# Attention scaled in place in PSUM, output residuals moved to VectorE, and an F gate placed in O's bank

### Which function is being tuned?

```python
h = jnp.maximum(_layernorm(x), 0.0)
q, k, v = split_heads(h @ W)                       # 4 heads of 32
scores = einsum('bhid,bhjd->bhij', q, k) / np.sqrt(HEAD_DIM) + mask
x = x + einsum('bhij,bhjd->bhid', softmax(scores), v)

h = jnp.maximum(_layernorm(x), 0.0)
h = relu(einsum('ts,bsh->bth', adj, h @ Wg0 + bg0))
h = relu(einsum('ts,bsh->bth', adj, h @ Wg1 + bg1))
for p in range(1, MAX_SKIP + 1):                   # MAX_SKIP = 4
    nw = Tv // p
    wins = h[:, :nw * p, :].reshape(Bv * nw, p, Hd)
    last = _lstm_last(Wih[p-1], Whh[p-1], bih[p-1], bhh[p-1], wins)
    h = h.at[:, arange(nw) * p + (p - 1), :].set(last)
x = x + h
# one LSTM step: g = x_t @ Wih.T + h @ Whh.T + bias; i, f, gg, o = split(g)
#   c = sigmoid(f) * c + sigmoid(i) * tanh(gg);  h = sigmoid(o) * tanh(c)
```

### What was edited?

The scaled attention is written back over its PSUM bank and the residual addition reads it there. The output residuals, which GpSimd did in two operations each, become one operation each on VectorE, put between the cell and the state of a step, or at the end; the stores of tokens 0 to 2 wait for the last of three, and the last stores go out group 1 first. Second steps of p = 3 and 4 keep F's sums beside O's, so all four token products come early. ScalarE computes three gates of the last item ahead of the tanh of the item before it. GpSimd's bias work waits for the last of the first normalizations. At p = 1, group 1's second item no longer has a gate computed ahead of the tanh before it.

```diff
@@ -42,6 +42,8 @@
                     self.place[gate] = (2 * b0 // nb, n * self.w) if fits else (2 * b0 // nb + 1, 0)
                 elif fits:
                     self.place[gate] = (F, n * self.w)
+        if t == 1 and p > 2:
+            self.place[F] = (O, self.w)
         self.first, self.last = t == 0, t == p - 1
         self.final = p == MAX_SKIP and self.last
 
@@ -141,7 +143,6 @@
         sum_64 = sb("sum_64", [P, HEADS * PB, N // 2])
         sum_32 = sb("sum_32", [P, HEADS * PB, N // 4])
         sum_16 = by_group("sum_16", [P, 2, HEADS * PB, N // 8])
-        att = by_group("att", [P, GB, HEADS, HD])
         shift_2 = sb("shift_2", [P, GROUPS, GB])
         neg_mean = sb("neg_mean", [P, GROUPS, GB])
         warm_bf = sb("warm_bf", [P, BANK], BF16)
@@ -166,8 +167,8 @@
         h2 = sb("h2", [P, SLOTS, WMAX])
         Q, WIN = MAX_SKIP, N // MAX_SKIP
 
-        half_h, out_sb = (T.rearrange("p a c n -> p (a c n)")[:, 0:N * B].rearrange(
-            "p (g q w b) -> p g q w b", g=GROUPS, q=Q, b=GB) for T in (prob[1], prob[0]))
+        out_sb = prob[0].rearrange("p a c n -> p (a c n)")[:, 0:N * B].rearrange(
+            "p (g q w b) -> p g q w b", g=GROUPS, q=Q, b=GB)
 
         ps = ctx.enter_context(nc.psum_tensor("ps", [P, 8, BANK], F32))
         PRE_T, PRE_Q, PRE_K, PRE_V = 4, 5, 6, 7
@@ -216,7 +217,7 @@
         gate_sums, gate_acts, cell_terms, cells, tanhs, h2_ready = (
             sem(n) for n in ("gate_sums", "gate_acts", "cell_terms", "cells", "tanhs", "h2_ready"))
         x2T_done, x2T_ready = ([sem(f"x2T{g}_{what}") for g in range(GROUPS)] for what in ("done", "ready"))
-        halved, out_stored = sem("halved"), sem("out_stored")
+        out_stored = sem("out_stored")
         out_early, out_last = ([sem(f"out{g}_{part}") for g in range(GROUPS)] for part in ("early", "last"))
 
         block = ctx.enter_context(nc.Block())
@@ -295,9 +296,9 @@
             sp.dma_start(W_lstm[:, 0], WihT).then_inc(lstm_w_loaded[0], 16)
             sp.dma_start(W_lstm[:, 1, 1:MAX_SKIP], WhhT[:, 1:MAX_SKIP]).then_inc(lstm_w_loaded[1], 16)
             for g in range(GROUPS):
-                sp.wait_ge(out_early[g], 1)
+                sp.wait_ge(out_early[g], Q - 1)
                 sp.dma_start(out[:, g, 0:Q - 1], out_sb[:, g, 0:Q - 1]).then_inc(out_stored, 16)
-            for g in range(GROUPS):
+            for g in reversed(range(GROUPS)):
                 sp.wait_ge(out_last[g], 1)
                 sp.dma_start(out[:, g, Q - 1], out_sb[:, g, Q - 1]).then_inc(out_stored, 16)
             sp.wait_ge(out_stored, 16 * 2 * GROUPS)
@@ -347,6 +348,7 @@
                 g_.tensor_tensor(W_lo[:, p], W_lstm[:, 0, p], W_hi[:, p].bitcast(F32), ALU.subtract)\
                     .then_inc(w_ready, 1)
 
+            pool.wait_ge(xn_ready, 4)
             pool.wait_ge(bias_loaded, 16)
             g_.tensor_tensor(bias[:], lstm_b_sb[:, 0], lstm_b_sb[:, 1], ALU.add).then_inc(bias_summed, 1)
             end = slice(2 * PART, ROWS)
@@ -393,21 +395,6 @@
                 g_.tensor_tensor(as_tokens(odd_lo[g], odd), tokens(odd), as_tokens(odd_hi[g], odd).bitcast(F32),
                                  ALU.subtract).then_inc(odd_ready, 1)
 
-
-            def add_residual(g, q, n):
-                g_.tensor_scalar(half_h[:, g, q], quarter(g, q), 0.5, 1.0, ALU.mult, ALU.mult).then_inc(halved, 1)
-                pool.wait_ge(halved, n)
-                return g_.tensor_tensor(out_sb[:, g, q], half_h[:, g, q], x2_quarter(g, q), ALU.add)
-
-            for g in range(GROUPS):
-                last_step = [it for it in items if it.p == MAX_SKIP - 1 and it.g == g][-1]
-                pool.wait_ge(h2_ready, last_step.n + 1)
-                pool.wait_ge(x2T_ready[g], 1)
-                for q in range(Q - 1):
-                    l = add_residual(g, q, (Q - 1) * g + q + 1)
-                l.then_inc(out_early[g], 1)
-            pool.wait_ge(h2_ready, steps[0][-1].n + 1)
-            add_residual(0, Q - 1, (Q - 1) * GROUPS + 1).then_inc(out_last[0], 1)
 
         @block.scalar
         def _(act):
@@ -552,12 +539,12 @@
             graph_H(1, 1)
             tanh(items[1])
 
-            ahead = False
+            ahead = 0
             for it, after in zip(items[2:], items[3:] + [None]):
-                gates(it, it.gates[1:] if ahead else it.gates)
-                ahead = after is not None and (after.p == 1 or it.p == MAX_SKIP and not it.first)
+                gates(it, it.gates[ahead:])
+                ahead = 3 if after is items[-1] else 1 if after and it.p == MAX_SKIP and not it.first else 0
                 if ahead:
-                    gates(after, after.gates[:1])
+                    gates(after, after.gates[:ahead])
                 tanh(it)
 
         @block.tensor
@@ -685,7 +672,7 @@
 
                 for gate in gates:
                     l = mm(as_tokens(gate_sums_of(it, gate), it), W_lstm[:, 0, it.p - 1, gate * P:(gate + 1) * P],
-                           tokens(it), start=True, stop=it.first)
+                           tokens(it), start=it.first or it.place[gate][1] == 0, stop=it.first)
                     if it.first:
                         l.then_inc(gate_sums, 1)
 
@@ -742,18 +729,20 @@
             def early(it):
 
                 used = {bank for bank, _ in it.ahead.place.values()}
-                return [gate for gate in it.gates if gate not in used]
+                return sorted((gate for gate in it.gates if it.place[gate][0] not in used), key=lambda g: it.place[g][1])
 
             def later_step(it):
 
 
-                pe.wait_ge(gate_acts, it.ahead.gates_done)
-                token_part(it, [gate for gate in it.gates if not it.ahead.first or gate not in early(it)])
+                rest = [gate for gate in it.gates if not it.ahead.first or gate not in early(it)]
+                if rest:
+                    pe.wait_ge(gate_acts, it.ahead.gates_done)
+                    token_part(it, rest)
 
                 pe.wait_ge(h2_ready, it.ahead.n + 1)
                 for gate in it.gates:
                     mm(gate_sums_of(it, gate), W_lstm[:, 1, it.p - 1, gate * P:(gate + 1) * P], before(h2, it),
-                       start=False, stop=True).then_inc(gate_sums, 1)
+                       start=False, stop=gate == O or it.place[gate][0] != it.place[O][0]).then_inc(gate_sums, 1)
 
             def residual_T(g, bank):
 
@@ -926,7 +915,8 @@
 
                 dve.wait_ge(o_done, 2 * g + half + 1)
                 dve.wait_ge(rec_ready[g][half], 1)
-                v_.tensor_tensor(att[g][:, pair_at(half)], att_bank(g, half).rearrange("p (b h d) -> p b h d", b=PB, h=HEADS),
+                att = att_bank(g, half).rearrange("p (b h d) -> p b h d", b=PB, h=HEADS)
+                v_.tensor_tensor(att, att,
                                  rec[g][:, half].rearrange("p (h b) -> p b h", b=PB).unsqueeze(3).to_broadcast(
                                      [P, PB, HEADS, HD]), ALU.mult).then_inc(att_ready, 1)
 
@@ -934,7 +924,7 @@
 
                 dve.wait_ge(att_ready, 2 * g + half + 1)
                 v_.tensor_tensor(xg(g)[:, pair_at(half)], xg(g)[:, pair_at(half)],
-                                 att[g][:, pair_at(half)].rearrange("p b h d -> p b (h d)"), ALU.add)\
+                                 att_bank(g, half).rearrange("p (b c) -> p b c", b=PB), ALU.add)\
                     .then_inc(x2_ready, 1)
 
             def read_residual(g, bank):
@@ -965,6 +955,10 @@
                 v_.scalar_tensor_tensor(part(H_lo[g], half), linear_bank(g, half), 0.0,
                                         part(H_hi[g], half).bitcast(F32), ALU.max, ALU.subtract)\
                     .then_inc(H_ready, 1)
+
+            def add_residual(g, q):
+
+                return v_.scalar_tensor_tensor(out_sb[:, g, q], quarter(g, q), 0.5, x2_quarter(g, q), ALU.mult, ALU.add)
 
             def cell_part(it):
 
@@ -1072,11 +1066,21 @@
             cell_part(items[1])
             split_H(1, 1)
             state(items[1])
-            for it in items[2:]:
+            for it in items[2:-2]:
                 cell_part(it)
+                if it.p == MAX_SKIP and it.t:
+                    add_residual(it.g, it.t - 1).then_inc(out_early[it.g], 1)
                 state(it)
                 if it.next and it.next.n in RESIDUAL_AT:
                     read_residual(*RESIDUAL_AT[it.next.n])
+            cell_part(items[-2])
+            add_residual(0, Q - 2).then_inc(out_early[0], 1)
+            add_residual(1, Q - 2).then_inc(out_early[1], 1)
+            cell_part(items[-1])
+            state(items[-2])
+            state(items[-1])
+            dve.wait_ge(h2_ready, items[-2].n + 1)
+            add_residual(0, Q - 1).then_inc(out_last[0], 1)
 
 
 def kernel(x, adj, L0_gnn_W, L1_gnn_Wg0, L1_gnn_bg0, L1_gnn_Wg1, L1_gnn_bg1, L1_gnn_Wih, L1_gnn_Whh, L1_gnn_bih,
```

### What does the profiler show before the change?

How to read it: one execution, slowest core, us unless ns; L and a number is a source line. 1 busy time by engine, 2 the same in 40 slices (tenths; PEclk the granted TensorE clock), 3 DMA queues, 4 the chain that set the end, 5 groups by cost and what they waited for, 6 DMA issues and landing times.

```text
span 84.1 us, 1628 instructions; the slowest of 8 cores (82.1 to 84.1 us)
## 1 busy us (share of the span) xinstructions
PE 74.5 (89%) x581; PEld 61.1 (73%) x581; DVE 54.4 (65%) x157; ACT 57.8 (69%) x170; POOL 29.8 (36%) x62
## 2 busy tenths in 40 slices
PE   2979999999979779999999999999999969999800
PEld 1313648767746457789899999999999959999700
DVE  2019994787899989554465665676666656765670
ACT  2401348488999977669689959776977768877730
POOL 5005148972999753640005230000000489000040
PEclk9999999999999999999999999999999999999996
DMA  0889893000000000000000000000000002200001
GB/s 0 182 234 252 249 279 155 8 0 0 0 4 4 0 8 0 0 0 0 0 0 0 0 0 8 0 0 0 4 0 8 0 0 94 94 0 0 0 28 35
DMA packets 1885, 3.45 MB, mean 41 GB/s; under 512 B 339, under 2 KB 1494, under 8 KB 1750
## 3 DMA queue, kind: packets, MB, share of 16 engines
q1 hardware_dynamic: 1590, 3.03, 12.8%
q10 hardware_dynamic: 288, 0.33, 1.8%
HBM read 2.84 MB, written 0.52 MB: 40 GB/s over the span
## 4 chain that ended last, share of the span: by engine, by line
PE 58%; DVE 18%; ACT 11%; DMA 6%; issue 3%; POOL 1%; POOLq 0%
PE ps L687 12%; PE ps L755 10%; DMA X<-x_in 6%; PE ps L767 4%; PE ps L619 3%; ACT tanh_c L471 3%; PE ps L653 3%; ACT xn L489 3%; PE ps L701 3%; PE ps L700 3%; PE ps L706 3%; DVE rmin L894 3%; PE ps L599 2%; DVE cell L983 2%; ACT gate_i L465 2%
## 5 line engine op out<-in xcount | busy, mean ns | idle before, releaser
L687 PE MATMUL ps<-H,W_lstm 128*128 128x128 f32 (+2 forms) x116 | 18.3, 301 | 0.8 <-DVE H L991 0.8
L687 PEld LDWEIGHTS ps<-H,W_lstm 128*128 128x128 f32 x116 | 15.9, 191 | 1.5 <-DVE H L991 1.0
L755 PE MATMUL ps<-h,W_lstm 128*128 128x128 f32 (+2 forms) x96 | 15.4, 304 | 0.0
L755 PEld LDWEIGHTS ps<-h,W_lstm 128*128 128x128 f32 x96 | 13.5, 191 | 0.3
L471 ACT ACTIVATE tanh_c<-cell 128x256 f32<-128x256 f32 (+2 forms) x22 | 7.9, 360 | 6.8 <-DVE cell L983 4.2
L398 POOL TENSOR_SCALAR prob<-H 128x128 f32<-128x128 f32 x7 | 2.3, 324 | 25.4 <-DVE H L991 25.4
L767 PE MATMUL ps<-warm_bf 128*128 128x512 bf16 x23 | 8.2, 515 | 2.1 <-DVE ones L1004 1.6
L465 ACT ACTIVATE gate_i<-ps,half_bias 128x256 f32<-128x256 f32 (+2 forms) x22 | 9.0, 408 | 1.5 <-PE ps L755 1.3
L465 ACT ACTIVATE gate_o<-ps,half_bias 128x256 f32<-128x256 f32 (+2 forms) x22 | 9.3, 424 | 0.0
L465 ACT ACTIVATE gate_g<-ps,bias 128x256 f32<-128x256 f32 (+2 forms) x22 | 9.0, 411 | 0.0
L321 POOL TENSOR_TENSOR rstd<-veps,minus_half 128x2 f32<-128x2 f32 x8 | 5.7, 713 | 8.0 <-DVE veps L870 7.8
(11 more groups left out here) (112 smaller groups left out, 157.4 us busy)
## 6 DMA issues: line engine op xcount, KB each, us to landing
W_lstm<-WihT_in SPq DMA_DIRECT2D x1, 1024.0 KB, 8.1
W_lstm<-WhhT_in SPq DMA_DIRECT2D x1, 768.0 KB, 9.9
out<-prob SPq DMA_DIRECT2D x2, 192.0 KB, 1.9
X<-x_in SPq DMA_DIRECT2D x1, 256.0 KB, 6.1
wqkv<-W_qkv_in ACTq DMA_DIRECT2D x1, 192.0 KB, 5.9
X<-x_in ACTq DMA_DIRECT2D x1, 128.0 KB, 5.5
X<-x_in SPq DMA_DIRECT2D x1, 128.0 KB, 5.3
adj_both<-adj_in SPq DMA_DIRECT2D x1, 128.0 KB, 5.6
```

The lines of the kernel that those rows point to most:

```text
L687: l = mm(as_tokens(gate_sums_of(it, gate), it), W_lstm[:, 0, it.p - 1, gate * P:(gate + 1) * P], tokens(it), start=True, stop=it.first)
L755: mm(gate_sums_of(it, gate), W_lstm[:, 1, it.p - 1, gate * P:(gate + 1) * P], before(h2, it), start=False, stop=True).then_inc(gate_sums, 1)
```

### What were the times without the change?

| | before |
|---|---|
| time, median of 3 runs | 85.64 us (85.58 to 85.75) |
| the profiled execution | 85.93 us |
| its span, slowest core | 84.1 us (cores 82.1 to 84.1) |
| TensorE matmul busy | 74.5 us (89%) |
| VectorE busy | 54.4 us (65%) |
| ScalarE busy | 57.8 us (69%) |
| GpSimd busy | 29.8 us (36%) |

### Faster or slower?

The kernel needs nearly the same time, 0.36% more.

The changed kernel takes 85.97 us (median of 20 runs) against 85.69 us before: ratio 1.0036, 95% interval 1.0018 to 1.0053. It is slower by 0.3 us where 0.5 us less was forecast. Medians are over all executions; ratios and mean spans leave out the few in which some cores ran at a lower granted clock.

The account below looks back on a forecast made before the run. Bounds: ScalarE in mid-attention, TensorE in the two shorter LSTM blocks, the gate, cell and tanh loop in the third, TensorE in the fourth. Sum -0.15 + 0.29 - 0.2 - 0.4 - 0.1 = -0.56, or 85.1 us; 84.5 to 85.7, 8 in 10.

Parts of the forecast that it names:

- Attention, forecast at -0.15 us: Attention: scaling in PSUM spares the residual addition its slow case, but ScalarE's order keeps most; with later bias work, 0.15 us off.
- Block 3, forecast at +0.29 us: Third LSTM block: two more records in the early batch push the residual transpose and everything behind back, +0.29 us, nothing returned.
- Block 4, the late pair of F products, forecast at -0.2 us: Fourth LSTM block: the late F products, 0.22 us on the chain, leave the stretch that TensorE bounds, -0.2 us.
- GpSimd's residuals moved to VectorE, forecast at -0.4 us: Fourth block: without GpSimd's residuals beside VectorE, the F term saves some 0.3 us and the state write 0.1 us.
- The end, forecast at -0.1 us in all: Last items: last cell -0.3 us without GpSimd and a tanh less in ScalarE's way, against added VectorE additions; -0.1 us.
- The rival that was named: End: later early stores delay the last, VectorE additions hold last states up 0.38 us; 86.0 us; slower by over 0.2%: 0.12.

### Why was the prediction wrong?

Times between marks are taken from the starts of ScalarE's 22 tanh operations on the cell, as means over the eight cores of one profile of each kernel.

**The main cause.** The change gained 1.0 us, a little more than the 0.85 us that was forecast as gains, and paid 1.3 us where 0.29 us was forecast. The largest cost is the placement of gate F in O's bank, 0.52 us, of which only the 0.29 us had been counted: with F back in its own bank and nothing else undone the kernel took 85.33 us instead of 85.97 us (ratio to the kernel before 0.9959, interval 0.9932 to 0.9985). The second is 0.36 us at the closing barrier, which one more small GpSimd operation removed (85.58 us). The third is an early gate dropped at p = 1, 0.24 us (85.59 us with it back). The fourth is 0.19 us at the issues of the last two stores. With the first three undone the kernel took 84.79 us, 0.8 us less than the kernel before measured beside it (85.60 us).

**Attention, forecast at -0.15 us: direction right, half of the size.** The start of the run, with the loads and TensorE's warm-up, varies by 2 us from core to core. Behind it, from VectorE's fifth operation on layer-norm statistics to the first LSTM tanh, the mean is 29.97 us in the kernel before and 29.65 us in each of the seven profiles of the changed kernel and its variants, 0.32 us less. Of this, 0.16 us was there before any attention was scaled. GpSimd's bias work no longer runs beside the last of VectorE's first normalizations, and the one operation that had taken 0.57 us beside it took 0.35 us. The rest came in the stretch in which the scaling was changed. The residual addition fell from 1.19 to 0.42 us, as foreseen, and ScalarE's order kept most of that away. The mechanism agrees with the Trainium skill, page "SBUF — State Buffer", section "Who interferes with whom": a VectorE operation with two inputs in SBUF contends with a GpSimd operation that reads SBUF. Here the same addition with one input in PSUM stayed at 0.42 us beside a busy GpSimd.

**The first LSTM blocks: a step left out.** At p = 1 group 1's second item lost a gate computed ahead of a tanh. The sum put no price on it, because the prediction took the first two blocks for bound by TensorE. They are so only by a small margin. In the kernel before TensorE came straight from the residual transposes to the products of block 2; with the gate's order changed it stood waiting for the state, and the stretch from the first to the eighth tanh grew from 16.05 to 16.29 us. With the gate back it is 16.05 us. That took back most of what attention had gained.

**Block 3, forecast at +0.29 us: the step was right and little more than half of the cost.** Two more records ahead of the residual transpose moved the first tanh of the block from 2.09 to 2.38 us behind the last one of block 2, as worked out. What the prediction missed is what sharing a bank does to the reader. The program's semaphores let ScalarE read a bank only when every sum in it is finished, and in the order I, G, F, O the F gate now waits for O's product as well. The F gate of group 0's second step, in the kernel before and in the changed one:

```profile
60.20 0.40 ACT L465 ACTIVATE gate_f<-ps,half_bias 128x168 f32<-128x168 f32 x1
```

```profile
60.48 0.40 ACT L452 ACTIVATE gate_f<-ps,half_bias 128x168 f32<-128x168 f32 x1
```

It started 0.28 us later against the clock of the run, and the interval from the block's first tanh to the one behind this gate grew from 3.31 to 3.54 us. In a block whose loop of gate, cell and tanh repeats every 2 us without slack, nothing catches this up: the block, which the prediction took for not bound by TensorE, waited for TensorE at this gate. With F in its own bank both intervals were back, to 2.10 and 3.31 us; that run undoes the early product and the shared bank at once, and the split between them is read from the traces.

**Block 4, the late pair of F products, forecast at -0.2 us: this step failed.** Taking 0.22 us of work off an engine's chain gains 0.22 us only if the engine has its next input then. Without the pair TensorE was through with group 0's state products before group 1's state was written:

```profile
70.67 0.29 DVE L988 SCALAR_TENSOR_TENSOR h<-gate_o,tanh_c 128x128 f32<-128x128 f32 x1 [0.38 <-ACT tanh_c L458]
```

Group 1's first state product started at 71.01 us, 0.20 us behind the last of group 0, where such records otherwise follow each other every 0.11 us. The stretch took 1.98 us, against 0.89 + 0.22 + 0.89 = 2.00 us with the pair. The pair had filled a wait.

**GpSimd's residuals moved to VectorE, forecast at -0.4 us: right.** The rest of block 3 fell from 6.26 to 5.95 us and block 4 up to its 20th tanh from 9.78 to 9.63 us (9.60 us with F back, so F has no part in it), 0.46 us together. The additions on VectorE did fit the waits for tanh. No run puts the residuals back on GpSimd alone; the cause is read from the operations that had been slow beside it (0.63 to 0.33 us for the F term).

**The end, forecast at -0.1 us in all: this step failed, by two terms behind the last operation.** Up to there it did better than forecast: from the 20th tanh to VectorE's last operation 4.44 us instead of 4.66 us. But the two last stores, which were 1.2 us apart in the kernel before, now come from one queue 0.4 us apart. The second waits for the issue of the first and takes 0.43 us itself instead of 0.33 us, and all stores have landed 1.83 us behind the last operation instead of 1.64 us. With one of them on ScalarE's queue it was 1.66 us, but that kernel's time was 86.07 us: its span became shorter, and the time outside the span longer, 2.12 us instead of 1.92 us. And from the landing to the end the barrier takes 0.73 us instead of 0.37 us.

**What lengthened the barrier.** With the residuals gone, GpSimd's program is shorter (48 counted operations instead of 62), and its second closing event came 0.4 us late on every core. One small operation added at 54 us with its wait, 30 us before the end, put it right, with a memset as well as with a two-input addition; so neither idle time nor the kind of operation is the cause, but where the program ends. In the four of eight profiles that have the late event, an 8 KB packet on one of the instruction queues comes 0.6 to 0.9 us behind the end of the span; in the other four it comes inside the span. The late event came ahead of that packet, so it did not wait for its arrival; how the two hang together stays open. The Trainium skill, page "Runtime: NRT & Kernel Launch", section "Instruction fetch mechanics", says that each engine's sequencer fetches its program in sequential blocks over a DMA queue of its own, and that the cost of crossing into the next block is mostly hidden. The packets on that queue agree with the first part; if the 0.36 us at the barrier is such a crossing, which no run shows, it was not hidden.

**The way to the other side.** The rival that was named, early stores standing in front of the last ones, did not happen, and the last states were not held up either: VectorE's last operation ended sooner, 4.44 us behind the 20th tanh instead of 4.66 us. That the rival's 86.0 us is the time that was measured is chance. The early stores' 384 KB were through by 81.0 us, and the last stores' data moved from 82.0 us on (stretches of the changed kernel: width, busy shares of the engines, clock, share of the DMA engines, GB/s):

```profile
80.00:81.00 1.00, 0.00 (x0) 0.00 (x0) 0.79 (x4) 0.40 (x2) 0.00 (x0) 1.00 0.96 344
81.00:81.50 0.50, 0.00 (x0) 0.00 (x0) 0.50 (x2) 0.00 (x0) 0.00 (x0) 1.00 0.03 9
81.50:82.00 0.50, 0.00 (x0) 0.00 (x0) 0.16 (x1) 0.00 (x0) 0.00 (x0) 1.00 0.00 0
82.00:82.50 0.50, 0.00 (x0) 0.00 (x0) 0.00 (x0) 0.00 (x0) 0.00 (x0) 1.00 0.42 121
```

**The sum, as measured in the intervals:** -0.32 (attention) + 0.24 (early gate) + 0.29 + 0.23 (block 3) - 0.31 - 0.15 (GpSimd off VectorE's way) - 0.22 (last items) + 0.19 (issues) + 0.36 (barrier) = +0.31 us, where the times say +0.28 us.

### What carries over to other kernels?

Work taken off a busy engine pays only as far as its next input is ready; look for the arrival of that input before counting the gain, and look at what a reader waits for before two results share a bank. The end of a kernel is more than its last operation: put a number on the issue of each last store and on the closing barrier, and compare the span's end with the last operation's end on every core. When a change does several things, a table of intervals between marks that all variants have tells their shares apart better than the times do, which here were known to about 0.2 us. Start the first interval behind the waits for loads: with them inside it, attention's 0.32 us would be lost in a spread of 2 us between cores.

### What was not expected of the hardware?

- The closing barrier depends on where GpSimd's program ends, not on how long it was idle: 0.73 us with its 48 operations, 0.38 us with 49 and 0.37 us with 62.
- When the added operation ran just ahead of the last stores, the second issue of SyncE took up to 1.26 us instead of 0.43 us, and the time gained at the barrier was lost again (85.98 us).
- Two issues on SyncE's queue one behind the other took 0.33 and 0.43 us; 1.2 us apart they took 0.33 us each.
- With one of the last stores on ScalarE's queue, the part of the time outside the slowest core's span grew from 1.92 to 2.12 us, while that span became 0.17 us shorter (times 85.97 and 86.07 us).
